# Six parts per query in DRAM, and one read of 48 rows per side of a stack

## The chip, the cores and the metric

The kernel runs on one Trainium2 chip, as one program on 8 cores that share nothing but the memory they read their inputs from. Each core takes 256 of 2048 query rows. The metric is the device time in microseconds (us) of the slowest core. TensorE is written PE (its weight loads PEld), VectorE DVE, ScalarE ACT, GpSimd POOL, SyncE SP; SP computes nothing and issues nearly all DMA transfers, in the order of its program.

## The reference, cut to what matters

One transformer layer over x of 2048 x 128: attention with 16 heads of 8 columns, a gated bias on the scores, and then a mixture of 8 experts of which each token uses two.

```python
x = L0_attn_hidden_states
x = x + attn(layernorm(x))
x = x + ffn(layernorm(x))

# attn
logits = li[:, :, None, :] + lj[:, None, :, :] + rel_b           # 3 classes per pair (i, j)
relation_probs = softmax(logits, axis=-1)
bias = einsum('bijk,hk->bhij', relation_probs, logical_bias)
gate = sigmoid(x @ gate_W.T + gate_b)                            # per query and head
scores = q @ k.T / sqrt(hd) + gate * bias
out = softmax(scores) @ v
```

The bias of a pair (i, j) in head h is a sum over classes of a probability, which depends on i and j, times a gated weight, which depends on i and h.

## The kernel before

**Units and steps.** A core's 256 queries are two tiles `t` of 128 (`QT`), and each tile is two halves `w` of 64 (`UQ`); a half of a tile is a unit, so there are four. A unit meets the 2048 keys in 16 steps of 128 keys. So there are 64 steps `k` (`STEPS`), and in each of them PE makes the scores of 64 queries, 16 heads and 128 keys in one of two pairs of PSUM banks, ACT takes their exponential (line 782), and two steps later PE multiplies it with the values (line 1462).

**How the bias gets into the scores.** PE adds the bias by matmuls of its own (`bias`, line 1374). Two class probabilities are kept, each as a 16-bit high part and a 16-bit low part (what rounding left over), so that four numbers `high0, low0, high1, low1` stand for a query and a key. For a matmul these must lie on partitions together with the queries: eight queries (`IB`) times six rows make 48 rows (`ROWS`), four rows with all four parts against the gate's high part, and two rows with the high parts again against the gate's low part. That is a stack. A stack has two sides `v` (partitions 0 to 63 and 64 to 127) and four blocks of eight queries per unit. `acur` holds the gated weights in the same 48 rows, spread on a diagonal.

**How a stack is made.** The probabilities are computed with queries on partitions (`prob`), for a tile `t` and a half `c` of the keys (1024 columns). ACT or POOL casts the high parts (`highs`), POOL subtracts to get the low parts (`lows`, line 563), both into `pp`. SP then writes `pp` to DRAM (`write_parts`, `p_dram`), and reads it back in the other arrangement (`read_stack`). A stack is read for a tile, a half of the keys and a unit, so there are eight, and (0, 1, 0) is read in two pieces of 512 key columns (`QUARTERS`), since its second quarter is ready late: its high parts come out of ACT beside the first steps. The second piece is signalled by `st_late` and used from step 12 on.

`read_stack` of before issues, behind its wait for the write, two transfers of 32 rows (`whole`, one per side, line 390), waits for each to land, and then issues two of 16 rows (`high`, line 394):

```python
for v in range(SIDES):
    sp.wait_ge(s[f"{landed}{c}{w}{v}"], ST_INS * t + 16)
    sp.dma_start(stacks[t, c][v * SIDE + WHOLE_ROWS:v * SIDE + ROWS, blocks, cols],
                 high[v]).then_inc(s[f"{landed}{c}{w}{v}"], 16)
```

The gates take the same way once, early and small: `gated` into `gparts` (POOL), to `a_dram`, and back into `ast`, from which POOL spreads `acur`.

**What sets the order.** Every engine's order is written out by hand; the engines meet at semaphores alone. SP's list runs through the stacks in the order in which steps need them, with the experts' weights (`load_w1`, `load_w2`) in between; a wait on SP holds up every transfer behind it. On PE, `bias_waits` waits for a stack at the first step that uses it (steps 0, 8, 12, 16, 24, 32, 40, 48, 56). After step 63 come the experts (lines 1531, 1545).

Of the kernel before, what the change touches and what calls it, by code (L numbers as in the profile page):

```python
# [16 lines left out]
F16 = mybir.dt.float16  # L17
# [5 lines left out]
P = 128  # L23
# [26 lines left out]
WHOLE_ROWS, ROWS = 4 * IB, 6 * IB  # L50
# [33 lines left out]
def build(nc, x, consts, w1, w2, out):  # L84

    a_dram = nc.dram_tensor("a_parts", [2, OWN, 4, H], F16, kind="Internal").ap()
    p_dram = nc.dram_tensor("p_parts", [QT * HALVES, P, 4, CW], F16, kind="Internal").ap()
# [110 lines left out]
def layer(nc, sb, sem, g):  # L198
# [4 lines left out]
    with ExitStack() as ctx:  # L203
# [25 lines left out]
        gparts = sb("gparts", [P, 2, QT, 2, 2, H], F16, ctx)  # L229
# [63 lines left out]
        for w in range(P // UQ):  # L293
            s[f"p_out{w}"] = sem(f"a_p_out{w}", ctx)
        for t in range(QT):
# [59 lines left out]
        with nc.Block() as block:  # L355

            @block.sync
            def _(sp):
# [14 lines left out]
                def parts_made(t, c, cols=WHOLE):  # L373
                    made = place(t, c, cols) + 2
                    sp.wait_ge(s["hi"], made)
                    sp.wait_ge(s["lo"], made)
# [27 lines left out]
                for z in range(2):  # L404
                    sp.dma_start(a_dram[z].rearrange("(t p) a h -> p t (a h)", p=P),
# [1406 lines left out]
```

## Time and profile before

| | |
|---|---|
| device time, median of 3 runs | 230.72 us (230.59 to 230.80) |
| span of the profiled execution, slowest core (core 4) | 227.0 us |
| spans of the eight cores | 221.6 to 227.0 us |
| the profiled execution's own device time | shown by no view; the median lies 3.7 us over the span |
| PE busy, weight loads beside it | 190.5 us (84%), 132.6 us |
| DVE, ACT, POOL busy | 161.4, 150.1, 100.4 us |
| DMA queue of SP | 17248 packets, 20.19 MB, 35.8% of 16 DMA engines |

The span runs from the first to the last instruction of a core. Device time is longer by what lies around it. A profile's views give, for the slowest core unless another is named: the chain of work that ended last, each instruction with the idle time before it and what ended that, the waits of SP's queue, the transfers with their time from issue to landing, and the clock granted to PE (1.00 is 2.4 GHz, 0.50 is 1.2 GHz).

### The profile page before, as it was taken

The numbers are of one execution on the slowest core, as the hardware profiler recorded it, in microseconds if no ns is written. First come the engines' busy times: TensorE is split into PE (matmuls) and PEld (weight loads), VectorE is DVE, ScalarE is ACT, GpSimd is POOL, SyncE is SP. The second block draws the span as 40 slices with busy tenths as digits, with TensorE's granted clock in tenths as the row PEclk, the third lists the DMA queues.
The fourth block names the chain that finished last, engine by engine and source line by source line (L and its number), as shares of the span: only waits on it lengthen the run. The fifth ranks groups of instructions, "written<-read, shape, count | busy, mean of one in ns | idle before, by whom it ended". The sixth has DMA issues, their size and how long they took to land.

```text
span 227.0 us, 7989 instructions; the slowest of 8 cores (221.6 to 227.0 us)
## 1 busy us (share of the span) xinstructions
PE 190.5 (84%) x3379; PEld 132.6 (58%) x3379; DVE 161.4 (71%) x388; ACT 150.1 (66%) x260; POOL 100.4 (44%) x110
## 2 busy tenths in 40 slices
PE   0189788965959992999999999979598999999995
PEld 0156223312536761666676677656365599999994
DVE  0965399979497991787898888936639257778673
ACT  2236999995546994489776866768556755655562
POOL 8920445594891567831900070956967004210000
PEclk9999999998896998599999999999979679999999
DMA  6600829244624134736556653624655000000000
GB/s 184 178 1 0 122 28 135 17 94 122 155 69 120 25 95 102 191 88 147 147 111 171 160 136 101 188 73 166 185 190 165 23 3 1 4 0 14 4 0 12
DMA packets 17427, 21.16 MB, mean 93 GB/s; under 512 B 3504, under 2 KB 11184, under 8 KB 16944
## 3 DMA queue, kind: packets, MB, share of 16 engines
q1 hardware_dynamic: 17248, 20.19, 35.8%
q8 instruction: 26, 0.43, 0.8%
q10 hardware_dynamic: 144, 0.47, 0.8%
q14 instruction: 9, 0.07, 0.1%
HBM read 14.69 MB, written 4.39 MB: 84 GB/s over the span
## 4 chain that ended last, share of the span: by engine, by line
PE 53%; DVE 20%; ACT 12%; DMA 7%; issue 6%; POOL 1%; DVEq 0%; ACTq 0%; SPq 0%; POOLq 0%
PE psO L1462 10%; PE psM L1545 6%; PE psS L1531 6%; PE psS L1374 6%; DVE mx L976 5%; PE psS L1417 5%; PE psS L1310 3%; PE psM L1326 3%; DMA pst<-p_parts 3%; ACT xn L782 3%; DMA xs<-x 2%; PE psM L1279 2%; DVE prob L958 2%; DMA p_parts<-pp 2%; ACT ex L689 2%
## 5 line engine op out<-in xcount | busy, mean ns | idle before, releaser
L782 ACT ACTIVATE xn<-psS 128x1024 f32<-128x1024 f32 x64 | 65.3, 1023 | 28.1 <-PE psS L1374 27.4
L976 DVE TENSOR_REDUCE mx<-psM 128x1 f32<-128x512 f32 x92 | 59.0, 685 | 11.8 <-PE psM L1326 10.9
L1326 PE MATMUL psM<-kst,qb 64*128 64x512 f16 x114 | 43.8, 400 | 7.2 <-DVE mx L963 4.4
L1462 PE MATMUL psO<-xn,V 128*17 128x128 f32 x1024 | 43.4, 290 | 0.0
L1417 PE MATMUL psS<-qb,kst 64*128 64x128 f16 x512 | 37.4, 226 | 0.2 <-ACT qb L768 0.2
L1374 PE MATMUL psS<-acur,pst 48*128 48x64 f16 x768 | 32.3, 197 | 5.2 <-DMA pst<-p_parts 4.1
L1374 PEld LDWEIGHTS psS<-acur,pst 48*128 48x128 f16 x768 | 22.1, 97 | 16.2 <-issue 9.2
L1462 PEld LDWEIGHTS psO<-xn,V 128*17 128x17 f32 x1024 | 23.6, 100 | 9.7 <-issue 4.1
L1417 PEld LDWEIGHTS psS<-qb,kst 64*128 64x128 f16 x512 | 25.3, 99 | 1.3 <-issue 0.7
L563 POOL TENSOR_TENSOR pp<-prob,pp 128x512 f16<-128x512 f32 (+1 forms) x7 | 16.8, 2409 | 13.7 <-ACT pp L706 13.4
L835 ACT ACTIVATE G<-psS,b1s 128x128 f32<-128x128 f32 x43 | 15.5, 367 | 10.6 <-PE psS L1531 5.5
L1168 DVE SCALAR_TENSOR_TENSOR hid<-psS,b1s,G 128x128 f32<-128x128 f32 x43 | 14.7, 348 | 10.2 <-ACT G L835 5.9
L1545 PE MATMUL psM<-pst,hid 128*128 128x128 f32 x128 | 21.1, 289 | 0.8 <-DVE xs L1181 0.7
L1531 PE MATMUL psS<-xp,prob 128*128 128x128 f16 x258 | 21.2, 228 | 0.0
L1326 PEld LDWEIGHTS psM<-kst,qb 64*128 64x128 f16 x114 | 10.7, 96 | 16.9 <-DVE mx L963 8.8
L1531 PEld LDWEIGHTS psS<-xp,prob 128*128 128x128 f16 x258 | 17.7, 102 | 1.2 <-issue 0.8
L1545 PEld LDWEIGHTS psM<-pst,hid 128*128 128x128 f32 x128 | 16.7, 191 | 1.5 <-issue 0.9
L553 POOL TENSOR_TENSOR prob<-prob,ex 128x1024 f32<-128x1024 f32 x6 | 14.1, 2353 | 5.4 <-ACT ex L689 5.4
L1310 PE MATMUL psS<-xT,dJb 128*128 128x512 f32 x24 | 13.1, 634 | 3.2 <-DVE qud L940 1.7
L963 DVE TENSOR_REDUCE mx<-psM 128x1 f32<-128x512 f32 x22 | 14.5, 683 | 1.0 <-PE psM L1326 0.8
L632 POOL TENSOR_SCALAR xT<-xT 128x1024 f32<-128x1024 f32 x4 | 4.3, 1063 | 19.3 <-DMA xT<-w 19.3
L835 ACT ACTIVATE G<-psO,b1s 128x128 f32<-128x128 f32 x21 | 7.7, 366 | 6.5 <-DVE hid L1168 4.2
(209 smaller groups left out, 327.9 us busy)
## 6 DMA issues: line engine op xcount, KB each, us to landing
p_parts<-pp SPq DMA_DIRECT2D x7, 512.0 KB, 4.3
pst<-p_parts SPq DMA_DIRECT2D x10, 256.0 KB, 3.7
xs<-w SPq DMA_DIRECT2D x8, 256.0 KB, 3.7
xT<-w SPq DMA_DIRECT2D x8, 256.0 KB, 4.1
pst<-w SPq DMA_DIRECT2D x4, 512.0 KB, 4.5
pst<-p_parts SPq DMA_DIRECT2D x14, 128.0 KB, 3.0
kst<-pst SPq DMA_DIRECT2D x12, 128.0 KB, 4.5
xs<-x SPq DMA_DIRECT2D x4, 256.0 KB, 5.6
```

What stands on the lines that cost most here:

```text
L563: nc.gpsimd.tensor_tensor(a[:, first:end, 1, cols], prob[:, t, c, first:end, cols], a[:, first:end, 0, cols], ALU.subtract).then_inc(s["lo ...
L782: nc.scalar.activation(ET[:, k % 2, :], psS[:, k % 2, :], ACT.Exp).then_inc(s["exps"], 1)
L835: nc.scalar.activation(G[:, n % PACE, :], banks[X2_BANKS[n % PACE]][:, 0:P], ACT.Gelu_apprx_tanh, bias=b1s[:, e, FT + ft:FT + ft + 1], sca ...
L976: nc.vector.reduce_max(mx[:, job.m:job.m + 1], max_banks[job.bank], AX_X).then_inc(s["mxused"], 1)
L1168: nc.vector.scalar_tensor_tensor(hid[:, to % 2, ft, :], banks[X1_BANKS[n % PACE]][:, 0:P], b1s[:, e, ft:ft + 1], G[:, n % PACE, :], ALU.ad ...
L1310: nc.tensor.matmul(banks[row % 4], dJb[:, r, :], xT[:, cols(c)], start=True, stop=True).then_inc(s["b_ps"], 1)
L1326: nc.tensor.matmul(out, qb[side, n, gr].rearrange("p z i -> p (z i)"), kst[side, gr, cols(c)], start=True, stop=True).then_inc(s["mxs"], 1)
L1374: return nc.tensor.matmul(score_bank(k, v).rearrange("p (h i) -> p h i", h=HPS)[:, :, at:at + IB], stacks[t, c][side, b, jj * P:(jj + 1) * P],
L1417: ins = nc.tensor.matmul(score_bank(k, v)[:, gr * P:(gr + 1) * P], kst[side, gr, j * P:(j + 1) * P], qb[side, n, gr].rearrange("p z i -> p ...
L1462: ins = nc.tensor.matmul(psO[32 * r:32 * r + VW, a * P:(a + 1) * P], V[:, j, at, :], ET[:, k % 2, at * P:(at + 1) * P], start=j == 0 and a ...
L1531: ins = nc.tensor.matmul(banks[bank][:, 0:P], w1p[:, e, wpart, here], xp[:, xpart, t, :], start=k == 0, stop=k == 2)
L1545: ins = nc.tensor.matmul(banks[SUM_BANK][:, 0:P], hid[:, to % 2, ft, :], w2s[:, e, ft, :], start=ft == 0, stop=ft == FT - 1)
```

## The change

In DRAM a query now has six parts (`PARTS`), the high ones twice, so that the 48 rows of a side lie there in the order in which a stack holds them. The high parts are written a second time by transfers of their own (`write_highs_again`, on semaphores `p_again`), issued before SP waits for the low parts. A side is read in one transfer of 48 rows. The rows of a stack stand in another order than before, and the gates' parts and the constant `diag` follow. `gparts` has six rows too, is written in one transfer and read in two.

```diff
-WHOLE_ROWS, ROWS = 4 * IB, 6 * IB
+PARTS = 6
+ROWS = PARTS * IB
...
-    a_dram = nc.dram_tensor("a_parts", [2, OWN, 4, H], F16, kind="Internal").ap()
-    p_dram = nc.dram_tensor("p_parts", [QT * HALVES, P, 4, CW], F16, kind="Internal").ap()
+    a_dram = nc.dram_tensor("a_parts", [OWN, PARTS, H], F16, kind="Internal").ap()
+    p_dram = nc.dram_tensor("p_parts", [QT * HALVES, P, PARTS, CW], F16, kind="Internal").ap()
...
-        ST_INS = 16 * 2
+        ST_INS = 16
...
                 def write_parts(t, c, w, cols=WHOLE):
                     k, mine = half_of(t, c), slice(w * UQ, (w + 1) * UQ)
-                    sp.dma_start(p_dram[k, mine, :, cols], pp[mine, k % 2, :, cols]).then_inc(s[f"p_out{w}"], 16)
+                    sp.dma_start(p_dram[k, mine, 0:4, cols], pp[mine, k % 2, :, cols]).then_inc(s[f"p_out{w}"], 16)
+
+                def write_highs_again(t, c, w, cols=WHOLE):
+
+                    k, mine = half_of(t, c), slice(w * UQ, (w + 1) * UQ)
+                    sp.dma_start(p_dram[k, mine, 4:PARTS, cols], pp[mine, k % 2, 0:4:2, cols]).then_inc(s[f"p_again{w}"], 16)
...
-                    whole = p_dram[k, mine, :, cols].rearrange("(b v i) a n -> v (i a) b n", v=SIDES, i=IB)
-                    high = p_dram[k, mine, 0:4:2, cols].rearrange("(b v i) r n -> v (i r) b n", v=SIDES, i=IB)
+                    rows = p_dram[k, mine, :, cols].rearrange("(b v i) a n -> v (i a) b n", v=SIDES, i=IB)
                     blocks = slice(w * UB, (w + 1) * UB)
                     sp.wait_ge(s[f"p_out{w}"], 16 * written)
+                    sp.wait_ge(s[f"p_again{w}"], 16 * written)
                     for v in range(SIDES):
-                        sp.dma_start(stacks[t, c][v * SIDE:v * SIDE + WHOLE_ROWS, blocks, cols],
-                                     whole[v]).then_inc(s[f"{landed}{c}{w}{v}"], 16)
-                    for v in range(SIDES):
-                        sp.wait_ge(s[f"{landed}{c}{w}{v}"], ST_INS * t + 16)
-                        sp.dma_start(stacks[t, c][v * SIDE + WHOLE_ROWS:v * SIDE + ROWS, blocks, cols],
-                                     high[v]).then_inc(s[f"{landed}{c}{w}{v}"], 16)
+                        sp.dma_start(stacks[t, c][v * SIDE:v * SIDE + ROWS, blocks, cols],
+                                     rows[v]).then_inc(s[f"{landed}{c}{w}{v}"], 16)
...
-                parts_made(0, 1, QUARTERS[1])
+                highs_made(0, 1, QUARTERS[1])
+                write_highs_again(0, 1, 0, QUARTERS[1])
+                lows_made(0, 1, QUARTERS[1])
                 write_parts(0, 1, 0, QUARTERS[1])
                 stack_landed(0, 0, 1)
                 read_stack(0, 1, 0, 3, QUARTERS[1], "st_late")
+                write_highs_again(0, 1, 1)
                 write_parts(0, 1, 1)
                 stack_landed(0, 1, 0, "st_late")
...
-                parts_made(1, 0)
+                highs_made(1, 0)
+                for w in range(P // UQ):
+                    write_highs_again(1, 0, w)
+                lows_made(1, 0)
                 write_parts(1, 0, 0)
...
                     for w, written in ((0, (1, 3)), (1, (1, 2))):
                         pool.wait_ge(s[f"p_out{w}"], 16 * written[c])
+                        pool.wait_ge(s[f"p_again{w}"], 16 * written[c])
```

The other stacks' `parts_made` are split in the same way. On SP, the part of the program that writes and reads the late quarter's stack stood thus before (a row is an instruction with its line, what it writes and reads, the shape of what is written, and the semaphores it waits for):

```order
L380 DMA p_parts<-pp 256x1x512 [waits a_lo,a_hi]
L390 DMA pst<-p_parts 32x4x512 [waits a_p_out0,a_st_in011,a_st_in010]
L390 DMA pst<-p_parts 32x4x512
L394 DMA pst<-p_parts 16x4x512 [waits a_st_late100]
L394 DMA pst<-p_parts 16x4x512 [waits a_st_late101]
L380 DMA p_parts<-pp 64x4096
L429 DMA xs<-w 128x512 [waits a_xn,a_xn_act,a_st_late101,a_st_late100]
```

At the same place it now stands thus:

```order
L388 DMA p_parts<-pp 64x2x512 [waits a_hi]
L383 DMA p_parts<-pp 64x4x512 [waits a_lo]
L398 DMA pst<-p_parts 48x4x512 [waits a_p_out0,a_p_again0,a_st_in011,a_st_in010]
L398 DMA pst<-p_parts 48x4x512
L388 DMA p_parts<-pp 64x2x1024
L383 DMA p_parts<-pp 64x4096
L430 DMA xs<-w 128x512 [waits a_xn,a_xn_act,a_st_late101,a_st_late100]
```

One transfer of the high parts came ahead of the wait for `a_lo`, the two reads of 16 rows with their waits are gone, and the writes for the second unit (`64x2x1024` and `64x4096`) now follow the reads with no wait between. POOL, PE, ACT and DVE keep their instructions and order; on POOL `gparts`' subtraction has half the elements and `highs` waits for `p_again` as well.

## Rows read from the trace of the kernel before

**Rows 1.** The costliest groups: busy us, mean ns | idle before, what ended it.
```profile
L1374 PE MATMUL psS<-acur,pst 48*128 48x64 f16 x768 | 32.3, 197 | 5.2 <-DMA pst<-p_parts 4.1
```
**Rows 2.** The chain that ended last, 77.7 to 89.6 us: start, us, what.
```profile
77.74 1.17 POOL pp L563
...
78.97 3.94 DMA p_parts<-pp
...
82.98 3.93 DMA pst<-p_parts
...
86.93 2.13 DMA pst<-p_parts
89.06 0.58 issue
```
**Rows 3.** Timeline of PE and ACT, core 4: start, us, instruction [idle before <-releaser].
```profile
63.66 0.41 PE L1374 MATMUL psS<-acur,pst 48*128 48x64 f16 x16
...
79.01 0.27 PE L1374 MATMUL psS<-acur,pst 48*128 48x64 f16 x4
...
80.90 1.02 ACT L782 ACTIVATE xn<-psS 128x1024 f32<-128x1024 f32 x1
...
89.64 0.37 PE L1374 MATMUL psS<-acur,pst 48*128 48x64 f16 x6 [4.08 <-DMA pst<-p_parts]
...
99.59 1.02 ACT L782 ACTIVATE xn<-psS 128x1024 f32<-128x1024 f32 x1
```
**Rows 4.** Timeline of SP's queue, core 4: start, us to issue, transfers.
```profile
51.56 0.78 SPq L390 DMA_DIRECT2D pst<-p_parts  x2
54.60 1.21 SPq L394 DMA_DIRECT2D pst<-p_parts  x2
...
62.55 0.79 SPq L390 DMA_DIRECT2D pst<-p_parts  x2
64.78 1.09 SPq L394 DMA_DIRECT2D pst<-p_parts  x2
...
87.75 0.47 SPq L380 DMA_DIRECT2D p_parts<-pp  x1
```
**Rows 5.** DMA queues and issues, 82.9 to 87 us: packets, MB; KB each, us to landing.
```profile
q8 instruction: 1, 0.02, 1.8%
pst<-p_parts SPq DMA_DIRECT2D x2, 128.0 KB, 3.9
```
**Rows 6.** The same view, 62.5 to 64.9 us; SP's queue alone moved data there.
```profile
q1 hardware_dynamic: 264, 0.25, 39.5%
...
pst<-p_parts SPq DMA_DIRECT2D x1, 64.0 KB, 2.1
```
**Rows 7.** The same view, 86.9 to 89.6 us.
```profile
pst<-p_parts SPq DMA_DIRECT2D x2, 64.0 KB, 2.2
```
**Rows 8.** Span and mean granted clock of two cores.
```profile
core 2: 226.3 us, clock 0.940
...
core 4: 227.0 us, clock 0.947
```
**Rows 9.** Core 4 by stretch: us, busy of each engine, clock, DMA share, GB/s.
```profile
89.00:90.00 1.00, 0.36 (x11) 0.39 (x13) 0.00 (x0) 0.00 (x0) 1.00 (x1) 0.58 0.88 198
...
90.00:93.00 3.00, 3.00 (x52) 1.76 (x47) 1.27 (x2) 0.36 (x1) 2.81 (x1) 0.50 0.95 249
...
94.00:96.00 2.00, 2.00 (x43) 1.39 (x37) 1.25 (x4) 0.99 (x2) 1.89 (x2) 0.50 0.80 167
```
**Rows 10.** Core 0 by stretch, the same columns.
```profile
94.00:96.00 2.00, 2.00 (x42) 1.55 (x38) 1.62 (x3) 1.02 (x1) 0.99 (x1) 0.64 0.60 214
```
**Rows 11.** Timeline of PE and ACT, core 0.
```profile
91.79 0.29 PE L1374 MATMUL psS<-acur,pst 48*128 48x64 f16 x6 [4.04 <-DMA pst<-p_parts]
...
94.60 1.02 ACT L782 ACTIVATE xn<-psS 128x1024 f32<-128x1024 f32 x1 [4.92 <-PE psS L1374]
...
100.50 1.02 ACT L782 ACTIVATE xn<-psS 128x1024 f32<-128x1024 f32 x1
```

More of the change, by code:

```diff
@@ L294, in layer @@
             s[f"p_out{w}"] = sem(f"a_p_out{w}", ctx)
+            s[f"p_again{w}"] = sem(f"a_p_again{w}", ctx)
         for t in range(QT):
@@ L371, in stack_keys, with highs_made, lows_made @@
                                          part[v * SIDE:(v + 1) * SIDE, here]).then_inc(s[f"k_in{half}"], 16)
[L373 to L376, printed above, removed]
+                def highs_made(t, c, cols=WHOLE):
+                    sp.wait_ge(s["hi"], place(t, c, cols) + 2)
+                def lows_made(t, c, cols=WHOLE):
+                    sp.wait_ge(s["lo"], place(t, c, cols) + 2)
@@ L403, in _ @@
                 sp.wait_ge(s["gparts"], 2 * QT)
-                for z in range(2):
-                    sp.dma_start(a_dram[z].rearrange("(t p) a h -> p t (a h)", p=P),
-                                 gparts[:, z].rearrange("p t r n h -> p t (r n h)")).then_inc(s["a_out"], 16)
+                sp.dma_start(a_dram.rearrange("(t p) a h -> p t (a h)", p=P),
+                             gparts[:, :, :, :].rearrange("p t a h -> p t (a h)")).then_inc(s["a_out"], 16)
                 stack_keys(1)
-                sp.wait_ge(s["a_out"], 16 * 2)
+                sp.wait_ge(s["a_out"], 16)
                 sp.wait_ge(s["zero_a"], 1)
-                for z in range(2):
-                    first, last = ((0, WHOLE_ROWS), (WHOLE_ROWS, ROWS))[z]
-                    from_queries = a_dram[z][:, 0:4:1 + z].rearrange("(b v i) a h -> v (i a) b h", v=SIDES, i=IB)
-                    for v in range(SIDES):
-                        sp.dma_start(ast[v * SIDE + first:v * SIDE + last, :, :], from_queries[v]).then_inc(s["a_in"], 16)
+                from_queries = a_dram.rearrange("(b v i) a h -> v (i a) b h", v=SIDES, i=IB)
+                for v in range(SIDES):
+                    sp.dma_start(ast[v * SIDE:v * SIDE + ROWS, :, :], from_queries[v]).then_inc(s["a_in"], 16)
                 def load_w1(e):
@@ L443, in _ @@
                 write_parts(0, 0, 1)
-                parts_made(0, 1, QUARTERS[0])
+                highs_made(0, 1, QUARTERS[0])
+                write_highs_again(0, 1, 0, QUARTERS[0])
+                lows_made(0, 1, QUARTERS[0])
                 for half in range(HALVES):
@@ L460, in _ @@
                 stack_landed(0, 1, 1)
-                parts_made(1, 0)
+                highs_made(1, 0)
+                for w in range(P // UQ):
+                    write_highs_again(1, 0, w)
+                lows_made(1, 0)
                 write_parts(1, 0, 0)
@@ L468, in _ @@
                 stack_landed(1, 0, 0)
-                parts_made(1, 1)
+                highs_made(1, 1)
+                write_highs_again(1, 1, 0)
+                sp.wait_ge(s["p_again1"], 16 * 3)
+                write_highs_again(1, 1, 1)
+                lows_made(1, 1)
                 write_parts(1, 1, 0)
@@ L593, in _ @@
                     twice = gated[:, t, :, :].rearrange("p r (a h) -> p r a h", a=1).to_broadcast([P, 2, 2, H])
-                    nc.gpsimd.tensor_copy(gparts[:, 0, t], twice).then_inc(s["gparts"], 1)
+                    nc.gpsimd.tensor_copy(gparts[:, t, 0:4, :].rearrange("p (r n) h -> p r n h", n=2),
+                                          twice).then_inc(s["gparts"], 1)
                 for t in range(QT):
-                    twice = gated[:, t, :, :].rearrange("p r (a h) -> p r a h", a=1).to_broadcast([P, 2, 2, H])
                     pool.wait_ge(s["gparts"], t + 1)
-                    nc.gpsimd.tensor_tensor(gparts[:, 1, t], twice, gparts[:, 0, t], ALU.subtract).then_inc(s["gparts"], 1)
+                    nc.gpsimd.tensor_tensor(gparts[:, t, 4:PARTS, :], gated[:, t, :, :], gparts[:, t, 0:4:2, :],
+                                            ALU.subtract).then_inc(s["gparts"], 1)
                 sums(1, 0)
@@ L603, in _ @@
                 sums(0, 2)
[L604 removed]
+                pool.wait_ge(s["a_in"], 16 * SIDES)
                 pool.wait_ge(s["acur"], 1)
```

10 lines of the change are left out of this document (5 added, 5 removed).

## The prediction

> **What bounds the kernel now.** I read the costliest groups first, since they say what ended an engine's idle time. All stacks together make PE wait for DMA for 4.1 us, out of 5.2 us idle ahead of line 1374 [rows 1]. The reader is to see that nine reads of stacks cost PE a single wait. The timeline places it: PE stands still for 4.08 us until 89.64, at step 12, which needs the late quarter [rows 3]. The chain of work that ended last runs through it and says what the wait is made of [rows 2]: POOL's second subtraction of low parts, 77.74 to 78.91; the write, 3.94; the first read, 3.93; the second read, 2.13; 0.58 until PE starts. From 78.97 to 89.64 that is 10.67 us of four steps in a row, with nothing beside them on the path. In the waits by engine no other wait of PE for a stack appears.
>
> Next, the clock. After the standstill PE runs at 0.50, half speed, on core 4 [rows 9]. Core 0 is the comparison: it stood as long (4.04) and was given its speed back sooner, 0.64 against 0.50 over 94 to 96 us [rows 9 to 11]. From PE's return to step 15's exponential core 4 takes 99.59 - 89.64 = 9.95 us, core 0 100.50 - 91.79 = 8.71 [rows 3, 11]: 1.24 us apart for the same work. Of all eight, the cores whose PE was back before the clock fell (0, 3 and 5) had the short stretch, those whose PE came back after it the long one. Core 4 is also the slowest, 227.0 us [rows 8].
>
> After step 12 the chain goes on through PE, DVE and ACT to the end with no DMA in it. So what the standstill loses, the end gains.
>
> **The change part by part.** *The second read goes.* Removed from the path: 2.13 and the 0.58 behind it, in which the second side's high rows, issued last, were still on their way. From the first read's issue to PE's start it was 89.64 - 82.98 = 6.66 us [rows 2, 3].
>
> *The first read grows* from 128 to 192 KB a side, from 256 to 384 KB a pair. What does a pair cost? The early quarter's, of the same size, needed 64.78 - 62.55 = 2.23 us until SP could go on, and a pair of 512 KB 54.60 - 51.56 = 3.04 [rows 4], so 128 KB more are worth 0.41. The late quarter's took 3.95, 1.7 more than the early one. What differs is a packet of instructions (queue q8, 0.02 MB) that fell into it [rows 5], where around the early one SP's queue was alone [rows 6]. It holds one of the 16 DMA engines, and that engine's share comes late. PE does the same instructions up to step 12 as before, so I expect the packet again. The low bound is half way between 2.23 and 3.04, 2.64, with no packet; the high one 3.95 x 1.5 = 5.93, if all of the time grows with the bytes. Start-up and the packet don't grow, the late engine's share does: I take 4.7, nearer to 3.95 + 0.41 than to 5.93. With 0.1 to PE's start, 4.8.
>
> *Two writes now follow the read with no wait between,* 256 + 512 KB for the second unit, where one of 512 KB followed the high rows before, issued at 87.75 [rows 4]. Those rows took 2.2 with that write behind them [rows 7], and 2.1 for the early quarter with nothing behind [rows 6]: 0.1. For 768 KB I take 0.2. So 6.66 becomes 5.0: **1.7 us gained**, with bounds of 0.6 (5.93 + 0.1) and 3.9 (2.64 + 0.1).
>
> The Trainium skill says in "DMA: Bandwidth & Descriptors", section "Anatomy of one DMA — SWDGE (gpsimd) path", that a transfer costs about 2.0 us fixed plus its bytes at 436 GB/s. By that only the fixed part would go, and the sum would be 2.0 in place of 1.7; the row of 2.13 fits it, but the late engine is in the rows as well, and they decide.
>
> *The extra write on the path's side.* The late quarter's high parts, 128 KB, are written again before the wait for the low parts. The read now waits for this too. SP can issue it when ACT's second cast is done, which is what POOL starts on at 77.74 [rows 2], 1.2 us ahead of the other write. Half the bytes of a write that took 3.94, started earlier: it lands first, and costs nothing. Its cover is POOL's 1.17 us; without that it would add 128 KB at 249 GB/s [rows 9], 0.5 us.
>
> *The other stacks, hidden.* Their extra writes (0.5 us each at that rate for 128 KB, 1 us for 256) and the round trips saved lie behind steps. The tightest is the first: its high rows were issued at 54.60 and 1.21 us after that, and PE starts on them at 63.66 [rows 3, 4], some 6 us after a landing of 2 to 3 us. POOL's new wait for `p_again` in `highs` is for writes that land before the parts are read, and POOL itself was waiting there for ACT. SP issues three instructions fewer. The gates' part saves POOL half of two small subtractions, far ahead of `acur`'s use, and its round trip was waited for by nobody.
>
> *The clock.* The standstill shrinks from 4.08 to about 2.4 us. I expect the clock still to fall: standstills of about 2 us elsewhere in the eight traces were followed by a fall on some cores, though not on others. But PE is back 1.7 us sooner, at about 87.9 on core 4, while the clock fell there at about 89.2 (0.58 as the mean of 89 to 90 us [rows 9]). That is core 0's order of events, and the short stretch: **1.2 us more** [rows 3, 11]. Bounds: 0 if the stretch stays long; 1.24 + 0.92 if the clock doesn't fall, 0.92 being what step 12's first stretch takes longer at core 0 (94.60 - 91.79 = 2.81 [rows 11]) than step 8's at full speed (80.90 - 79.01 = 1.89 [rows 3]).
>
> **The sum.** The profiled execution spans 227.0 us; its own device time is not shown, and the median of the runs is 3.7 us over its span, which I take to lie around it. Core 4: 227.0 - 1.7 - 1.2 = 224.1. Core 2, at 226.3 [rows 8], had the long stretch too and stays below that; a core with the short one gains 1.7 alone, but none of those was over 224.8. So 230.72 - 2.9 = **227.8 us**.
>
> **The rivals.** *Shorter wait, same clock* (0.20): the stretch at half speed keeps its length, 230.7 - 1.7 = 229.0. For it: five of eight cores had the long one, and the slowest of eight counts, so one unlucky core is enough. Against: PE returns earlier against the same fall.
>
> *The clock doesn't fall* (0.12): 1.7 + 1.24 + 0.92 = 3.9, 226.9. For it: gaps of 2 us elsewhere are not always followed by a fall. Against: all eight cores would have to escape.
>
> *No late engine* (0.07): the read takes 2.64, 3.9 + 1.2 = 5.1 or more, 225.6 and below. It needs the packet of instructions to miss the read, though PE's progress decides when it comes.
>
> *The change doesn't do what it says* (0.09): SP's one read takes as long as its two did, because the read grows to the full 5.93 and the writes behind it take the rest, 0.6 us; 230.7, within 0.2% of before, about 0.5 us, which is as near as a measurement of this kernel can tell from no change.
>
> *Slower* (0.07): the writes behind the read share the DMA engines with it evenly, and the read lands only when the queue is empty. 384 + 768 KB at 249 GB/s are 4.7 us, with 0.9 to start and the late engine's 1.7 it is 7.3 in place of 6.66: 0.6 us later, 231.3. It decides once the read takes over 6.6 us. For it: the first of them is issued some 0.8 us behind the read, about when its data begin to flow. Against: the 0.1 us of rows 6 and 7. The Trainium skill, same page, section "Queues, rings and completion order", has each DMA engine consume descriptors in ring order; by this rule the writes wait for the read and the rival falls.
>
> **How the numbers follow.** The forecast gets 0.45, the rivals as above. Faster: 0.45 + 0.20 + 0.12 + 0.07 = 0.84; same 0.09; slower 0.07. The range leaves out the slower case, the case without a late engine and part of the one without an effect: 226.0 to 230.2. The forecast's own range is 227.0 to 228.5.
>
> **What would show it.** In the profile after: no transfer of 16 rows; PE's wait ahead of line 1374 at step 12 about 2.4 us, ending about 5.0 us after the late read's issue; the late read at 4.7 us to landing with one q8 packet in its window; write and read alone left of the DMA steps in the chain; and the short stretch at half speed on cores such as core 4. It would be wrong if the read takes over 6 us, if the write lands later than 4 us after its issue, if the long stretch at 0.50 stays on the slowest core, or if falls of the clock later in the steps, which vary among the cores, hit the slowest one harder.

## The result, and the profile after

The changed kernel is slower: 231.53 us (median of 20 runs, 229.39 to 234.71) against 230.57 (20 runs of the kernel before beside them); ratio 1.0083, 95% interval 1.0049 to 1.0117, so under 1%, but clear of noise. Medians here are over all executions, ratios over those alone in which neither half of the cores was slowed by a lower granted clock, which happens whatever the kernel. The prediction, 227.8 in a range of 226.0 to 230.2, was wrong, and wrong in sign. The profiled execution spans 228.8 us on its slowest core, 227.0 before [rows 8].

Step 12 first. Here is the chain of work that ended last, of the kernel after, core 6 (start, duration, what):

```profile
81.26 4.29 DMA p_parts<-pp
...
85.68 4.17 DMA pst<-p_parts
89.85 0.54 issue
90.40 0.37 PE psS L1392 x5
```

These answer to [rows 2]: one read is left, and from its issue to PE's start it takes 90.40 - 85.68 = 4.72 us in place of 6.66. PE's timeline has the wait as 2.51 us here; the mean of the eight cores' timelines falls from 4.05 to 2.09 us. PE is back at 89.21 in place of 90.90 in the mean. What the change was expected to take off step 12, it took off.

The clock on core 4 behind that wait (windows; the last columns are granted clock, DMA share and GB/s):

```profile
92.00:94.00 2.00, 2.00 (x40) 1.55 (x38) 1.86 (x3) 1.02 (x1) 2.00 (x1) 0.51 0.78 174
94.00:96.00 2.00, 2.00 (x50) 1.54 (x42) 1.26 (x5) 1.32 (x2) 1.66 (x2) 0.63 0.39 106
96.00:98.00 2.00, 2.00 (x54) 1.45 (x46) 1.59 (x3) 1.59 (x2) 1.85 (x3) 1.00 0.97 202
```

This is core 0's short stretch of [rows 10], where core 4 had the long one [rows 9]. The cores differ, though: on cores 2, 3 and 5 the clock stays at 1.00 up to 98 us, and core 6, now the slowest, still has a long stretch at 0.50:

```profile
94.00:96.00 2.00, 2.00 (x38) 1.31 (x37) 1.51 (x4) 0.65 (x2) 2.00 (x2) 0.50 0.57 136
```

The loss lies later. PE's timeline of core 6 after (in brackets the idle time ahead of the instruction, and what ended it):

```profile
102.55 0.37 PE L1344 MATMUL psM<-kst,qb 64*128 64x512 f16 x1 [1.50 <-issue]
...
127.42 0.39 PE L1344 MATMUL psM<-kst,qb 64*128 64x512 f16 x1
130.86 0.37 PE L1392 MATMUL psS<-acur,ex 48*128 48x64 f16 x6 [3.05 <-issue]
```

"issue" means that PE waited for nothing that the profile shows. Standstills of 0.8 to 3.7 us stand on all eight cores between 95 and 155 us, most put down to "issue", a few to ACT's `xn`, none to a transfer. Summed over PE's idle times above 0.7 us there, they come to 4.61 us a core; before it was 0.62, most of it put down to DVE.

What was PE short of? On the same core, what SP issued ahead of the second one:

```profile
121.52 0.80 SPq L398 DMA_DIRECT2D pst<-p_parts  x2
122.36 0.47 SPq L383 DMA_DIRECT2D p_parts<-pp  x1
128.86 0.83 SPq L430 DMA_DIRECT2D xT<-w  x2
```

And the transfers from 120.6 to 128.0, then from 128.1 to 130.9 (queue, kind: packets, MB, share of 16 DMA engines; then the issues, with KB each and us from issue to landing):

```profile
q1 hardware_dynamic: 477, 1.19, 80.5%
issues: line engine op xcount, KB each, median us to landing
pst<-p_parts SPq DMA_DIRECT2D x2, 384.0 KB, 5.6
p_parts<-pp SPq DMA_DIRECT2D x1, 512.0 KB, 7.1
...
q8 instruction: 1, 0.02, 2.4%
```

In the kernel before, core 6, while the same stack is read (122.2 to 126.2 us), a packet of q8 gets through beside SP's transfers:

```profile
q1 hardware_dynamic: 251, 0.42, 46.4%
q8 instruction: 1, 0.02, 1.9%
```

The profile marks q8 as instructions. Every kernel here loads 26 such packets of 16 KB, one to some 262 of PE's 6822 records (matmuls, weight loads and its sequencer's instructions); that they are PE's is read from what follows. In the change no packet of q8 starts for 7.4 us: SP's queue has two reads and a write in it, 1280 KB in a row. The packet starts at 128.13, when the first DMA engines come to the end of their shares of that run (the last of its data end at 128.9), takes 1.08, and PE goes on 1.65 us after its end. So it is at the larger standstills of the other cores: PE is back 1.3 to 1.8 us after the end of the packet. In all sixteen profiled kernels together 135 of PE's idle times above 0.7 us between 95 and 155 us are put down to "issue", and each of them ends 1.2 to 2.0 us after a packet of q8. By PE's own count the packet is late: the eleventh of the 26 starts at PE's 3003rd record here, and at the 2859th in the kernel before.

The clock then adds its part (core 6 after, windows):

```profile
125.00:128.00 3.00, 2.81 (x67) 1.74 (x59) 2.94 (x6) 2.04 (x4) 0.00 (x0) 1.00 1.07 222
128.00:131.00 3.00, 0.14 (x5) 0.17 (x7) 0.56 (x1) 1.28 (x3) 0.00 (x0) 0.88 0.44 85
131.00:134.00 3.00, 3.00 (x57) 2.00 (x56) 0.83 (x2) 0.56 (x1) 0.57 (x1) 0.50 0.56 171
134.00:137.00 3.00, 3.00 (x57) 2.06 (x56) 1.96 (x4) 1.79 (x3) 2.85 (x3) 0.50 0.96 193
```

The books, as means over the cores of when PE starts a given record: at its 2000th it is 2.5 us ahead (104.3 against 106.8). From there to the 3500th, the second tile's stacks, it needs 33.1 us against 27.4: 5.7 lost. In that stretch the granted clock stayed at 1.00 on all eight cores before, and fell on seven of them after; the share that was not granted comes to 2.1 us a core, beside 4.0 us more of standstills. From there to the 5830th record PE needs 47.4 us against 48.8, the difference being between the 5570th and the 5830th, where PE waits for DVE's `wts`. -2.5 + 5.7 - 1.4 = +1.8, as much as the slowest core's span grew (227.0 to 228.8), and the mean of the eight (224.4 to 226.2).

Two rows of the page sum up the traffic, for the slowest core (q1 as above; line 1392 answers to [rows 1]):

```profile
q1 hardware_dynamic: 17952, 22.27, 42.1%
...
L1392 PE MATMUL psS<-acur,pst 48*128 48x64 f16 x768 | 32.6, 196 | 3.5 <-DMA pst<-p_parts 2.5
```

2.08 MB more than before, and 6.3 points more of the DMA engines' time.

### The profile page after: what moved, and what is told of

The parts are those of the page before. It is cut to its first block, busy times and chain, and to the rows that moved or that the text cites. A ratio compares the mean times of both kernels' runs of the same rounds, so it can differ in the third digit from the quotient of the medians.

```text
span 228.8 us, 7980 instructions; the slowest of 8 cores (222.4 to 228.8 us)
## 1 busy us (share of the span) xinstructions
PE 190.7 (83%) x3379; PEld 132.7 (58%) x3379; DVE 157.5 (69%) x388; ACT 150.5 (66%) x260; POOL 100.2 (44%) x110
## 4 chain that ended last, share of the span: by engine, by line
PE 56%; DVE 15%; ACT 11%; issue 8%; DMA 4%; POOL 1%; ACTq 0%; DVEq 0%; SPq 0%; POOLq 0%
PE psO L1480 11%; PE psS L1392 7%; PE psM L1563 6%; PE psS L1435 6%; PE psS L1549 5%; DVE mx L994 4%; PE psS L1328 3%; PE psM L1344 3%; DMA p_parts<-pp 2%; DMA pst<-p_parts 2%; PE psM L1297 2%; DVE prob L976 2%; ACT xn L800 2%; ACT ex L707 2%; PE psS L1315 1%
## 5 line engine op out<-in xcount | busy, mean ns | idle before, releaser
L1344 PE MATMUL psM<-kst,qb 64*128 64x512 f16 x114 | 45.2, 412 | 8.9 <-DVE mx L981 4.6
L1435 PE MATMUL psS<-qb,kst 64*128 64x128 f16 x512 | 37.9, 227 | 0.2 <-ACT qb L786 0.2
L1435 PEld LDWEIGHTS psS<-qb,kst 64*128 64x128 f16 x512 | 26.2, 100 | 2.4 <-issue 1.8
L1549 PE MATMUL psS<-xp,prob 128*128 128x128 f16 x258 | 19.9, 219 | 0.0
L1549 PEld LDWEIGHTS psS<-xp,prob 128*128 128x128 f16 x258 | 16.6, 98 | 0.8 <-issue 0.4
L1392 PE MATMUL psS<-acur,ex 48*128 48x64 f16 x256 | 10.0, 198 | 4.0 <-issue 3.9
## 6 DMA issues: line engine op xcount, KB each, us to landing
kst<-pst SPq DMA_DIRECT2D x12, 128.0 KB, 4.5
```

Source lines behind the costliest of these rows:

```text
L1344: nc.tensor.matmul(out, qb[side, n, gr].rearrange("p z i -> p (z i)"), kst[side, gr, cols(c)], start=True, stop=True).then_inc(s["mxs"], 1)
L1392: return nc.tensor.matmul(score_bank(k, v).rearrange("p (h i) -> p h i", h=HPS)[:, :, at:at + IB], stacks[t, c][side, b, jj * P:(jj + 1) * P],
L1435: ins = nc.tensor.matmul(score_bank(k, v)[:, gr * P:(gr + 1) * P], kst[side, gr, j * P:(j + 1) * P], qb[side, n, gr].rearrange("p z i -> p ...
L1549: ins = nc.tensor.matmul(banks[bank][:, 0:P], w1p[:, e, wpart, here], xp[:, xpart, t, :], start=k == 0, stop=k == 2)
```

## The experiments

Ratios are to the kernel before, run beside on the same chip; the first row's median is the one beside the change. "Step 12" is PE's wait there, in us, mean of the cores. "Standstills" are PE's idle times over 0.7 us between 95 and 155 us, a core; "stretch" is PE's 2000th to 3500th record, mean of the cores. The last three columns are from one profiled execution each. The theories A to I are set out in the expectations.

| kernel | median us | ratio [95%] | step 12 | standstills | stretch |
|---|---|---|---|---|---|
| before | 230.57 | 1 | 4.05 | 0.62 | 27.4 |
| the change | 231.53 | 1.0083 [1.0049, 1.0117] | 2.09 | 4.61 | 33.1 |
| e1 paced | 233.74 | 1.0186 [1.012, 1.0251] | 1.92 | 4.16 | 30.0 |
| e2 extra writes alone | 230.02 | 1.0015 [0.9971, 1.006] | 3.89 | 0.11 | 27.2 |
| e3 reads together | 225.85 | 0.9845 [0.9804, 0.9886] | 2.12 | 1.45 | 29.3 |
| e4 late quarter together | 228.11 | 0.9921 [0.9884, 0.9957] | 2.49 | 0.34 | 27.1 |
| e5 32 + 16 rows | 229.11 | 0.9971 [0.9929, 1.0013] | 2.48 | 1.57 | 28.9 |
| e6 16 + 16 + 16 rows | 231.77 | 1.011 [1.0051, 1.0168] | 3.01 | 1.70 | 28.6 |
| e8 first tile together | 228.73 | 0.994 [0.9896, 0.9983] | 2.76 | 0.96 | 27.8 |
| e9 32 + 16, second tile | 229.44 | 0.9963 [0.9922, 1.0004] | 2.05 | 1.78 | 29.4 |
| e10 together, extra writes | 228.85 | 0.9942 [0.9901, 0.9983] | 2.31 | 1.09 | 28.4 |
| e12 48 rows, no extra writes | 230.39 | 0.9945 [0.9888, 1.0002] | 2.33 | 3.51 | 31.8 |

**Pacing the second tile (e1).**

```diff
 read_stack(1, 0, 0, 4)
-write_parts(1, 0, 1)
 stack_landed(1, 0, 0)
+write_parts(1, 0, 1)
...
 read_stack(1, 1, 0, 5)
+stack_landed(1, 1, 0)
 sp.wait_ge(s["p_out1"], 16 * 3)
 write_parts(1, 1, 1)
-stack_landed(1, 1, 0)
```

> The changed kernel, and in the second tile (t=1) SP lets each read of 48 rows land before it issues the write that stood right behind it: the same bytes, packets and instructions, only never read and write in a row. Theory A (a run of transfers in a row holds back PE's packet of instructions, queue q8, and PE stands still without work near 113 and 127 us): the longest run falls from 1.28 MB to 1.0 MB, the packets near 107 to 132 us start 2 us or more sooner, the standstills of 1.3 to 3.7 us there vanish or fall under 1 us, and the time falls below the kernel before, to 227.5 to 229.5 us. Theory B (the 2.08 MB more that lie on the DMA engines cost time whatever their order): 231 to 232 us, standstills as they were. Theory C (POOL's and SP's new waits for the second write of the highs): as B, or later still, 231.5 to 233, since the second unit's write comes later.

Worse, 1.0186 and 233.74 us, past every theory's range, and the standstills stay, at other places. The stretch is 3.1 us shorter than in the change; the rest of the loss lies behind it (from the 3500th to the 5830th record 54.6 us against 47.4) and was not taken apart. In part the pacing moved the run instead of cutting it: on core 0 the held-back write (113.17) now stands in a row with the next unit's extra writes and write, 1.5 MB. But the read of 48 rows now stood alone, and its rate can be read. Transfers of core 0 in the paced kernel, 106.2 to 113.1 us:

```profile
DMA packets 417, 0.80 MB, mean 116 GB/s; under 512 B 32, under 2 KB 32, under 8 KB 416
...
q8 instruction: 1, 0.02, 1.4%
...
ex<-p_parts SPq DMA_DIRECT2D x2, 384.0 KB, 5.6
```

That packet of q8 starts at 111.62, as the read's data end, and PE stands still ahead of

```profile
114.48 0.27 PE L1392 MATMUL psS<-acur,pst 48*128 48x64 f16 x5 [1.81 <-issue]
```

So the one read, 768 KB with no write behind it, is enough to hold the packet back; six of the eight cores have such a standstill of 1.27 to 2.85 us between 112 and 116 us.

The same kernel by windows, core 0:

```profile
109.00:110.00 1.00, 1.00 (x41) 0.69 (x30) 0.94 (x3) 0.84 (x2) 1.00 (x1) 1.00 1.11 152
110.00:111.00 1.00, 1.00 (x35) 0.59 (x30) 1.00 (x2) 0.66 (x1) 0.87 (x1) 1.00 1.07 172
```

And the kernel before, core 0, while its first read of the same stack (32 rows a side) runs:

```profile
110.00:111.00 1.00, 1.00 (x33) 0.65 (x25) 1.00 (x3) 0.74 (x1) 0.95 (x1) 1.00 0.77 256
111.00:112.00 1.00, 1.00 (x31) 0.78 (x27) 0.46 (x2) 0.67 (x3) 1.00 (x1) 1.00 0.90 236
```

Engines busy all the time, and still only 152 to 172 GB/s against 236 to 256: packets of 2 KB took some 230 ns, where most took 84 before. So a new suspect, the transfer of 48 rows itself (theory D).

**The extra writes alone (e2).**

```diff
+def write_highs_again(t, c, w, cols=WHOLE):
+    k, mine = half_of(t, c), slice(w * UQ, (w + 1) * UQ)
+    sp.dma_start(p_more[k, mine, :, cols], pp[mine, k % 2, 0:4:2, cols]).then_inc(s[f"p_again{w}"], 16)
```

> The kernel before, with its two reads per stack and the wait between them, and the changed kernel's extra writes of the high parts added at the same places (into a tensor of their own that nobody reads), with POOL's wait for them. Theory A: the longest run of transfers in a row is 1.0 MB (two extra writes and one of 512 KB), against 0.77 MB before; packets at most 1 to 2 us later, few standstills, 230.3 to 231.5 us. Theory B: the whole price of the bytes without the gain at step 12, that is 231.5 + 2 to 3 = 233.5 to 234.5 us. Theory C: POOL's wait is there too, so as B.

1.0015, a little under A's 230.3 us, and one standstill, of 0.84 us, on one core. More bytes alone (theory B) and POOL's new wait alone (theory C) both fall.

**Both reads issued together (e3), and for the late quarter alone (e4).**

```diff
 for v in range(SIDES):
-    sp.wait_ge(s[f"{landed}{c}{w}{v}"], ST_INS * t + 16)
     sp.dma_start(stacks[t, c][v * SIDE + WHOLE_ROWS:v * SIDE + ROWS, blocks, cols],
```

> The kernel before, only that SP does not wait for a stack's first read to land before it issues the second: no more bytes than before, no layout changed. Step 12's wait loses most of the second read's 2.13 us (four issues of 0.4 us each in a row in place of two keep some 0.8 of it): 1.3 to 1.9 us less, with the clock's share 1 more. Theory A: in the second tile the queue now holds 512 + 256 + 512 KB = 1.28 MB in a row, as in the changed kernel; packets near 113 and 127 us start late and PE stands still there for 1 to 3 us; 229.5 to 231.5 us. Theory B: no more bytes, so no new standstills, and the gain stays: 227.5 to 229 us. Theory C: no new wait either, as B.

> The kernel before, only that for the late quarter alone (the read that step 12 waits for) SP issues the second read without waiting for the first. All other stacks keep their wait, so the second tile's transfers stand as before. Theories A, B and C agree here: the gain at step 12 as in the changed kernel, 1.3 to 1.9 us less wait and up to 1.2 us from the clock, and no standstill over 1 us near 113 and 127 us: 227.5 to 229.5 us. If it stays at 230.5, the gain at step 12 is given back even without anything new in the second tile, and A is not what cost the change its gain.

e3 is the fastest kernel of the study, 0.9845, some 2.4% below the change's ratio: no second round trip, no extra byte, no transfer of 48 rows. Theory A's standstills are there (1.45 us a core; 1.2 to 1.7 us near 113 and 125 us on five cores), but not on the other three, and the time came out below A's and even B's figures. So the length of the run is not the whole of it; its rate matters. e4 gave what all theories said.

**The same bytes in other pieces (e5, e6).**

```diff
-for v in range(SIDES):
-    sp.dma_start(stacks[t, c][v * SIDE:v * SIDE + ROWS, blocks, cols],
-                 rows[v]).then_inc(s[f"{landed}{c}{w}{v}"], 16)
+for first, last in ((0, 32), (32, ROWS)):
+    for v in range(SIDES):
+        sp.dma_start(stacks[t, c][v * SIDE + first:v * SIDE + last, blocks, cols],
+                     rows[v][first:last]).then_inc(s[f"{landed}{c}{w}{v}"], 16)
```

> The changed kernel, and only the read of a stack differs: each side's 48 rows come in two transfers, the first 32 rows and the last 16, issued in a row with no wait between (four issues a pair in place of two). Layout, extra writes, bytes, packets of 2 KB and their order in DRAM are those of the change. Theory D (a transfer of 48 rows is cut badly among the 16 DMA engines: in the paced kernel its packets of 2 KB took some 230 ns against 84 in the kernel before, so the pair of 768 KB alone took 6.9 us): packets near 84 to 150 ns, the pair of 768 KB about 1.5 us sooner through, the standstills of PE near 113 and 127 us shrink to under 1.7 us as with the reads together, and the time is 225.5 to 228 us. Theory E (the layout of six parts in DRAM is slow to read, whatever the transfers' shape): 230.5 to 232 us, as the change. Theory A (the length of the run in the queue): the same 1.28 MB in a row, so 230.5 to 232 us too.

> As the split into 32 and 16 rows, but three transfers of 16 rows for each side (six issues a pair, 0.8 us more of issuing than 32 + 16). Theory D in the form that only the three rows an engine are bad: as good as 32 + 16, less the issues, 226 to 229 us. Theory D in the form that the places of the rows in SBUF matter (rows 16 apart or near each other share a way in): 16 rows at a time are no better than 48, packets of 150 to 300 ns, 229 to 232 us. By the Trainium skill's page SBUF, section Door 1, groups of four partitions share one of the ports, and 16 rows in a side reach only four of them. Theory E: 231 to 233 us.

e5 tells most: with the layout, the bytes and the extra writes of the change, and only the shape of the reads different, the ratio goes from 1.0083 to 0.9971 and the standstills from 4.61 to 1.57 us; in the stretch the granted clock doesn't fall on any core. The layout (theory E) is cleared of most of the loss. The median missed my 225.5 to 228: something of A's is left. PE's timeline of core 6, e5, at the place of the 3.05 us above:

```profile
130.29 0.19 PE L1393 MATMUL psS<-acur,ex 48*128 48x64 f16 x1 [1.64 <-issue]
```

Three pieces of 16 rows (e6) gave 1.011 and 231.77 us, in the range expected if the rows' places in SBUF matter, and in theory E's too. Its standstills are no worse than e5's, though; step 12's wait is 0.5 us longer, and the rest of its loss over e5 is spread over the later steps and not explained here.

**The reads by themselves (e7).** Behind the last output, SP issues groups of reads, each when the one before has landed.

```diff
+for n, run in enumerate(runs):
+    for rows, first, last in run:
+        for v in range(SIDES):
+            sp.dma_start(stacks[0, 0][v * SIDE + first:v * SIDE + last, 0:UB, :],
+                         rows[v][first:last]).then_inc(s[f"probe{n}"], 16)
+    sp.wait_ge(s[f"probe{n}"], 16 * SIDES * len(run))
```

> The changed kernel, and after its last write SP issues reads of a stack by themselves, each group once the one before has landed: a pair of sides of 48 rows as in the change (768 KB), of 32 + 16, of 16 + 16 + 16, of 32 alone (512 KB), of 16 alone (256 KB, rows 0 to 15, then rows 32 to 47), of 64 rows (1 MB), of 48 rows whose rows lie 4 KB apart in DRAM, of 48 rows whose rows stand next to each other, and one side of 48 alone, twice (384 KB). The outputs are written before. Theory D, places in SBUF: 48 rows about 5 us, 64 rows no longer than 48, 16 rows no shorter than 32 but for 0.3 us, 32 + 16 about the sum of the data of 32 and 16 (4 us), the DRAM pattern makes no difference. Theory D, three rows an engine: 48 rows 5 us in any DRAM pattern, 64 rows 4 to 4.5 us, 16 rows 2.2 us. Theory E: 48 rows 5 us in the layout of the change and 4 us in the two others. Size alone, at 250 GB/s behind a start of 1.3 us: 2.3 us for 256 KB, 3.4 for 512, 4.4 for 768, 5.5 for 1 MB, however cut.

The time over all (291.91 us) holds these extra reads and tells nothing else. Issues of core 0: the pair of 48 rows, then 32 + 16, then 64 rows (KB each, us from issue to landing):

```profile
pst<-p_parts SPq DMA_DIRECT2D x2, 384.0 KB, 5.2
...
pst<-p_parts SPq DMA_DIRECT2D x2, 256.0 KB, 3.4
pst<-p_parts SPq DMA_DIRECT2D x2, 128.0 KB, 4.2
...
pst<-p_parts SPq DMA_DIRECT2D x2, 512.0 KB, 5.8
```

From the start of a group's first packet to the end of its last, over the eight cores:

| group | KB | us of data |
|---|---|---|
| 48 rows, both sides | 768 | 4.7 to 5.1 |
| 32 + 16 | 768 | 3.6 to 4.6 |
| 16 + 16 + 16 | 768 | 4.5 to 5.2 |
| 32 | 512 | 2.3 to 2.6 |
| 16 (rows 0 to 15) | 256 | 1.4 to 2.0 |
| 16 (rows 32 to 47) | 256 | 1.4 to 2.4 |
| 64 | 1024 | 5.0 to 5.5 |
| 48, rows 4 KB apart in DRAM | 768 | 4.6 to 5.2 |
| 48, rows next to each other | 768 | 4.6 to 5.5 |
| 48, one side | 384 | 2.4 to 2.8 |

48 rows need nearly as long as 64, which are a third more bytes; the pattern in DRAM makes no difference to them. So the shape counts, and not the bytes alone. Why it does is argued, not shown. The Trainium skill, page "SBUF — State Buffer", section "Door 1: The DMA port swizzle", says that groups of four partitions share a port and that partition p and p + 32 have the same one. By that 48 rows load four ports with eight rows each and four with four, 64 rows all eight with eight: the busiest port carries 8 x 4 x 2 KB = 64 KB a side in both, and at the page's 27.2 GB/s a port that is an estimate of 2.4 us a side, 4.8 a pair if the sides follow one another, as one side's 2.4 to 2.8 us suggest. The probe agrees for 48 and, with half of it, 32 rows, and nearly for 64. For 16 rows the estimate is 2.4 us a pair too, and 1.4 to 2.0 and 1.4 to 2.4 were measured; I had expected them no shorter than 32 but for 0.3, which missed. And for 32 + 16 it is 4.8 us, no less than for 48 in one, where 3.6 to 4.6 were measured. So the ports alone don't tell why the cut in two helps.

**First tile alone (e8).**

```diff
 for v in range(SIDES):
-    sp.wait_ge(s[f"{landed}{c}{w}{v}"], ST_INS * t + 16)
+    if t == 1:
+        sp.wait_ge(s[f"{landed}{c}{w}{v}"], ST_INS * t + 16)
```

> The kernel before with the two reads of a stack issued together in the first tile alone (t=0: five stacks, the late quarter among them); the second tile's reads keep their wait. It tells where the gain of the reads together (225.9 us) beyond that of the late quarter alone (228.1 us) comes from. If from the first tile: 225.5 to 226.5 us, and without the standstills of 1.2 to 1.7 us near 112 and 123 us. If from the second tile, whose stacks and writes land sooner: 227.5 to 228.5 us. By theory A, standstills there under 1 us in either case.

228.73, and ratios of 0.994 here and 0.9921 in e4: e3's gain beyond the late quarter comes from the second tile. There SP gets on sooner; on core 0 it issues the weights behind the stacks (xs<-w) at 132.9 us in e3, at 142.3 in the kernel before. That this is what gains is not shown: the mean span of the eight cores is 222.0 us in e3 and 222.4 in e4, and only the slowest core's differs (223.8 and 226.4).

**What the second tile needs (e9, e10, e12).**

```diff
+for first, last in ((0, ROWS),) if t == 0 else ((0, 32), (32, ROWS)):
```

That is e9. e10 is e3 with the writes of e2. e12 is the change with

```diff
-p_dram = nc.dram_tensor("p_parts", [QT * HALVES, P, PARTS, CW], F16, kind="Internal").ap()
+p_dram = nc.dram_tensor("p_parts", [HALVES, P, PARTS, CW], F16, kind="Internal").ap()
...
-write_highs_again(1, 1, 0)
-sp.wait_ge(s["p_again1"], 16 * 3)
-write_highs_again(1, 1, 1)
```

and the two extra writes of `(1, 0)` gone as well.

> The changed kernel, with the reads of the second tile (t=1) alone cut into 32 + 16 rows; the first tile, with the late quarter that step 12 waits for, keeps one transfer of 48 rows. So far: PE's standstills of over 0.7 us between 95 and 155 us come to 0.62 us a core in the kernel before, 4.61 in the change, 1.57 with all reads cut into 32 + 16 (229.1 us). Theory D (the 48-row transfers of the second tile hold the DMA engines, PE's packets of instructions come late): as with all reads cut, 1 to 2 us a core there, 2.1 us at step 12, 228.5 to 229.5 us. Theory F (the loss is made in the first tile, and shows later): 231 us, 4 us or more.

> The kernel before with its two reads issued together, and the extra writes of the high parts beside it into a tensor that nobody reads: what the change does in bytes and in waits, without its layout, without transfers of 48 rows and without the gates' part. Each alone gave 0.9845 (reads together) and 1.0015 (extra writes). Theory G (the extra writes cost nothing, as alone): 0.985 to 0.988, 226 to 227 us. Theory A (they lengthen the run in SP's queue once nothing waits between reads and writes): as the cut into 32 + 16 rows, 0.995 to 0.999, 228.7 to 229.6 us. If it is 0.985, what is left between the cut (0.9971) and the reads together is the layout's or the gates'.

> The changed kernel, without the extra writes of the second tile: its parts lie where the first tile's lay, so that the highs read with the gates' low parts are the first tile's (that part of the output is computed from other data; times, transfers of 48 rows and instructions are as in the change). The run in the queue is 1.28 MB of a read of 48 rows and a write, no extra writes between. Theory D alone (the 48-row transfers make the loss): standstills of 3 to 4.6 us a core between 95 and 155 us, 230.5 to 231.5 us. Both needed (slow transfers and the extra bytes each take a part): 1.5 to 3 us, 228 to 230 us. The extra bytes alone: as the reads together, 226 to 227 us.

e9 equals e5 (0.9963, standstills 1.78): what the cut gains, it gains in the second tile. e10 (0.9942) lies between e3 and e5: extra writes that cost nothing beside waiting reads cost about 1% beside reads that don't wait. e12 keeps 3.51 of the 4.61 us of standstills and 31.8 of the 33.1 us of the stretch without the extra writes, and gains 1.4% all the same, as much time as e9: it is 1.3 us quicker in the stretch and 0.6 behind it. Its standstills are in the range set for the 48 rows alone, its ratio answers to the range set for both (228 to 230 us). So both take a part: the larger part of the stretch goes with the 48 rows, and the time comes back by either edit. Its interval touches 1.

**Pacing e3 (e11).** The edit of e1, on e3.

> The kernel before with its two reads issued together, and in the second tile the writes that stand behind a read are issued only when it has landed. No extra bytes. Theory A: the run in the queue is 0.77 MB in place of 1.28 MB, the standstills between 95 and 155 us fall from 1.45 us a core to under 0.7, and the time from 225.9 to 224.5 to 225.7 us. If the later writes delay what needs them more than that (stacks of the second unit, the weights behind them in SP's order): 226 to 228 us. This is also the try at a faster kernel than the reads together.

230.33, ratio 0.9972 [0.9925, 1.0019]: the gain is lost, and more than the second of the two expectations had it (226 to 228). The standstills were to fall under 0.7 us a core; on cores 4 to 7 they come to 0.76 to 3.67 us. As in e1 the held-back write joins the next one: on core 6 two of 512 KB are issued in a row at 111.56. e3 stays the best.

**A run of transfers, and nothing else (e13, e14).** That SP's queue makes the packet late had been read from traces only.

```diff
 read_stack(1, 0, 0, 4)
+for n in range(4):
+    sp.dma_start(p_more[n], pp[0:UQ, 0]).then_inc(s["p_more"], 16)
+sp.wait_ge(s["p_more"], 16 * 4)
 write_parts(1, 0, 1)
```

In e14 the wait stands inside the loop.

> The kernel before, and behind the second tile's first stack SP issues four writes of 512 KB each in a row, into memory that nobody reads; then it waits for all four and goes on as before. No engine but SP waits for them. It asks whether a run of any transfers in SP's queue holds back PE's packets of instructions, without the change's reads, layout or waits. Theory A: some 2 MB at 250 GB/s hold the engines for 8 us from about 114 us on; a packet due near 117 us starts 3 us or more late, and PE, which waits for no semaphore, stands still for 1.5 to 4 us on most cores between 117 and 127 us: 232 to 235 us. Rival H (PE's packets don't wait for the queue; the standstills have another cause): no standstill over 1 us there; the time rises only by what SP's later reads lose, 230.5 to 232 us.

> The same four writes at the same place, but each is issued when the one before has landed: the same bytes, and SP goes on later still. Theory A: no run is longer than 512 KB, packets at most 2 us late, no standstill over 1 us between 117 and 127 us; later in the steps something may wait for SP's reads, which are some 8 us later than with the row: 231 to 235 us, from waits on transfers, not from PE standing still for nothing. Rival I (the bytes, not the row): standstills as with the row.

e13, core 6: what SP issued, then the transfers from 111.3 to 118.95 us, then PE:

```profile
112.00 5.62 SPq L471 DMA_DIRECT2D p_more<-pp  x4
```

```profile
q1 hardware_dynamic: 339, 1.48, 86.5%
issues: line engine op xcount, KB each, median us to landing
p_more<-pp SPq DMA_DIRECT2D x4, 512.0 KB, 7.7
```

```profile
119.29 0.25 PE L1380 MATMUL psS<-acur,pst 48*128 48x64 f16 x3
121.30 0.21 PE L1380 MATMUL psS<-acur,pst 48*128 48x64 f16 x2 [1.63 <-issue]
```

e14, core 6, transfers from 112.3 to 118 us:

```profile
q1 hardware_dynamic: 179, 0.79, 58.7%
q8 instruction: 1, 0.02, 1.0%
...
p_more<-pp SPq DMA_DIRECT2D x2, 512.0 KB, 4.2
```

The lines of e13 and e14 answer each other. With the row there is no packet of q8 in 7.6 us, and PE stands still for nothing between 117 and 122 us on all cores but one, 0.70 to 2.42 us. One by one a packet gets through, and no core has an idle time over 0.7 us between 105 and 127 us. That is theory A in a kernel whose reads, layout and waits for the parts are those of before. It was smaller than the 1.5 to 4 us I had put down. In e14 standstills of 0.8 to 1.0 us come later, between 128 and 136 us, on cores 0, 5 and 7. The times, 236.42 and 239.18 us (ratios 1.0273 [1.0135, 1.0411] and 1.0448 [1.0347, 1.0549]), lie over both ranges, as they hold what SP's later reads lose: in e14 PE waits 4.6 to 7.0 us for a stack near 140 us.

## Why the prediction was wrong, point by point

**The second read goes:** right. 5.0 us forecast from the read's issue to PE's start, 4.72 measured; the read took 4.17 for the 4.7 assumed, and a packet of q8 fell into it as expected. The standstill was to be 2.4 us and is 2.09 in the mean; PE was to be back 1.7 us sooner and is, by 1.69 in the mean. (The sum's own terms, 4.7 and 0.2, make 4.9 and not 5.0; nothing hangs on it.)

**The extra write ahead of it costs nothing:** nearly. The read waited for the parts' write, which took 4.29, 0.35 more than [rows 2], on another core.

**The clock behind step 12:** right in the mean, and partly by luck. PE's 1290th to 1500th record took 5.90 us before and 4.77 after in the mean, 1.1 for the 1.2 forecast. But that mean is made of three cases: on cores 2, 3 and 5 the clock didn't fall (some 3.9 us), on four cores the short stretch came (4.9 to 5.1), and on core 6 the long one stayed, 6.1 us for 6.3 before. Core 6 is the slowest now, and the prediction had put a long stretch on the slowest core among its signs of being wrong.

**"The other stacks, hidden":** the step that failed. It asked whether PE waits for these transfers, and it does not: no standstill of the second tile names one. It did not ask what else needs the DMA engines while they run. It priced extra writes at 0.5 to 1 us each and gave the longer reads no price of their own. What the runs showed in its place: in the second tile a pair of 48-row reads and a write stand in SP's queue in a row; such reads ran at 152 to 172 GB/s in e1, where those of 32 rows ran at 236 to 256 before; PE's next packet of instructions starts only when that run comes to its end; PE stands still for 4.0 us a core more, and the clock falls again behind it. Price 5.7 us between PE's 2000th and 3500th record, against 2.5 gained. The extra writes were not free there either (e10, e12). The row that hinted at it was in hand: the prediction used a packet of q8 in the late read [rows 5] to explain why that read was slow, and did not turn the question round.

**The size of a pair's read** was scaled from 32-row transfers, 0.41 us for 128 KB more. At step 12 that did no harm. For a pair of 768 KB the same scale, 3.04 + 2 x 0.41 = 3.9 us, is short: 5.6 was measured.

**The rivals.** Slower, at 0.07, came true, but not by its mechanism: the late read was not held up by the writes behind it, and that its 231.3 lies near the 231.53 measured is luck. "Falls of the clock later in the steps" stood among what would make it wrong, without a price and without the cause. The Trainium skill, page "Runtime: NRT & Kernel Launch", section "Instruction fetch mechanics", calls the cost of crossing an instruction block mostly hidden; here it was 3.05 us on core 6, so the measurement decides against it under such a load. The rule that speaks for the loss is in the Trainium skill, page "DMA: Bandwidth & Descriptors", section "Queues, rings and completion order": a DMA engine changes to another queue only when it has drained a whole packet of descriptors. The late packets agree in kind, in that they start behind two reads and a write in the change and behind four writes in e13; whether such a run is one turn or several, no run here shows.

## What to carry to other kernels

A transfer that nobody waits for still has a price where its engines carry something else: before calling a longer or earlier transfer hidden, look at which queues share the DMA engines in that stretch, the instruction packets among them, and how long the queue then runs without a pause. Look also at whether a pause in one place makes a longer run in the next (e1, e11). To remove a round trip, first try dropping the wait between two transfers (e3, 0.9845) before merging them into one with more bytes and another shape (1.0083). One transfer is not better than two for being one: time its shape by itself.

## What the runs showed of the hardware

- A read into 48 rows a side takes nearly as long as one into 64 (4.7 to 5.1 us for 768 KB, 5.0 to 5.5 for 1 MB); its pattern in DRAM made no difference (4.6 to 5.5). In 32 + 16 rows the same 768 KB take 3.6 to 4.6.
- 2 MB of writes in a row, that no engine but SP waited for, made PE stand still for 0.70 to 2.42 us on seven of eight cores; the same writes one by one did not, at that place.
- PE was back 1.3 to 1.8 us after the late packet's end, in the change, at its larger standstills between 95 and 135 us; over all profiles, at 135 standstills, 1.2 to 2.0 us.
- One read of 768 KB into 48 rows a side, with no transfer behind it, was enough for such a standstill: 1.27 to 2.85 us on six of eight cores (e1).
